# Three score banks and one transpose bank in PSUM, with one more product per body

## The edit

The eight PSUM banks are dealt anew: `sc_ps` has three banks for scores instead of two, `et_ps` one for transposed embeddings instead of two. A product then waits for the copy three products before it, and a front for the copy of the front just before it. From body 26 on, the fourth gap has nine products instead of eight, 23 in a body instead of 22, so 40 products leave the tail (332 instead of 372). The passes over the table are cut anew for this; there are 468 loads instead of 452. `FILLS` gets a second tuple for odd bodies, equal to the first.

```diff
+SCORE_BANKS = 3
 FILLS = (
-    (10, (1, 3, 2, 8, 1, 4)),
-    (18, (1, 3, 2, 8, 2, 6)),
-    (22, (1, 3, 2, 8, 1, 4)),
-    (26, (1, 3, 2, 8, 2, 6)),
+    (10, (1, 3, 2, 8, 1, 4), (1, 3, 2, 8, 1, 4)),
+    (18, (1, 3, 2, 8, 2, 6), (1, 3, 2, 8, 2, 6)),
+    (22, (1, 3, 2, 8, 1, 4), (1, 3, 2, 8, 1, 4)),
+    (26, (1, 3, 2, 9, 2, 6), (1, 3, 2, 9, 2, 6)),
 )
@@ PASSES: (tiles of users, first piece, end)
-    ((2,), 0, 12),
-    ((2, 3), 12, 38),
-    ((2, 3), 76, 94),
-    ((2, 3, 4), 94, 98),
-    ((3, 4), 0, 12),
-    ((3, 4), 38, 64),
-    ((3, 4, 5), 64, 76),
-    ((4, 5), 12, 38),
-    ((4, 5, 6), 76, 77),
-    ((5, 6), 0, 12),
-    ((5, 6), 38, 64),
-    ((5, 6), 94, 98),
-    ((4, 5, 6), 77, 78),
-    ((4, 5, 6, 7), 78, 94),
-    ((6, 7), 12, 38),
-    ((6, 7), 64, 76),
-    ((7,), 0, 12),
-    ((7,), 38, 64),
-    ((7,), 76, 78),
-    ((7,), 94, 98),
+    ((2,), 0, 16),
+    ((2, 3), 16, 38),
+    ((2, 3), 76, 98),
+    ((3,), 0, 4),
+    ((3, 4), 4, 16),
+    ((3, 4), 38, 72),
+    ((3, 4, 5), 72, 76),
+    ((4, 5), 0, 4),
+    ((4, 5), 16, 38),
+    ((4, 5), 76, 90),
+    ((4, 5, 6), 90, 98),
+    ((5, 6), 4, 16),
+    ((5, 6), 38, 60),
+    ((6, 7), 0, 1),
+    ((5, 6, 7), 60, 72),
+    ((6, 7), 1, 4),
+    ((6, 7), 16, 38),
+    ((6, 7), 72, 90),
+    ((7,), 4, 16),
+    ((7,), 38, 60),
+    ((7,), 90, 98),
@@ gaps_of
-    return next((gaps for first, gaps in reversed(FILLS) if i >= first), (0,) * GAPS)
+    return next((gaps[i % 2] for first, *gaps in reversed(FILLS) if i >= first), (0,) * GAPS)
@@ build
-        et_ps = [ps(f"et_ps{n}", [P, 512]) for n in range(2)]
-        sc_ps = [ps(f"sc_ps{n}", [P, 512]) for n in range(2)]
+        et_ps = ps("et_ps", [P, 512])
+        sc_ps = [ps(f"sc_ps{n}", [P, 512]) for n in range(SCORE_BANKS)]
@@ TensorE: product, front
-                if n >= 2:
-                    pe.wait_ge(copied, n - 1)
-                nc.tensor.matmul(sc_ps[n % 2][:, 0:cols(q, c)], final_t[:, m * P:(m + 1) * P],
+                if n >= SCORE_BANKS:
+                    pe.wait_ge(copied, n - SCORE_BANKS + 1)
+                nc.tensor.matmul(sc_ps[n % SCORE_BANKS][:, 0:cols(q, c)], final_t[:, m * P:(m + 1) * P],
-                if use >= 2:
-                    pe.wait_ge(et_copied, use - 1)
+                if use >= 1:
+                    pe.wait_ge(et_copied, use)
                 for n, t in enumerate(chunk_tiles(c)):
-                    done = nc.tensor.transpose(et_ps[use % 2][:, n * P:(n + 1) * P], emb[f % EMBS][:, t, 0:HID], ident)
+                    done = nc.tensor.transpose(et_ps[:, n * P:(n + 1) * P], emb[f % EMBS][:, t, 0:HID], ident)
@@ ScalarE: copy_score, copy_front
-                                     sc_ps[n % 2][:, 0:cols(q, c)], ACT.Copy).then_inc(copied, 1)
+                                     sc_ps[n % SCORE_BANKS][:, 0:cols(q, c)], ACT.Copy).then_inc(copied, 1)
-                                     et_ps[use % 2][:, 0:P * len(t)], ACT.Copy).then_inc(et_copied, 1)
+                                     et_ps[:, 0:P * len(t)], ACT.Copy).then_inc(et_copied, 1)
```

## The program it belongs to

```python
item_emb = emb_table[seq]                       # 1024 x 200 x 128
u = item_emb @ s_w + s_b                        # as 4 capsules of 128
for _ in range(3):
    c = softmax(where(mask == 0, -10000, capsule_b), axis=capsules)
    v = squash(einsum('bks,bksd->bkd', c, u))
    capsule_b = capsule_b + einsum('bksd,bkd->bks', u, v)
w = softmax(einsum('bd,bkd->bk', last_item, v), axis=-1)
final = einsum('bk,bkd->bd', w, v)
score = final @ emb_table.T                     # 1024 x 100000, the output
```

## The kernel as it stood

| | |
|---|---|
| time, median of 3 | 2464.78 us (2463.72 to 2466.28) |
| the profiled execution's own time | 2463.58 us |
| its span | 2461.8 us |
| busy: PE, PEld, DVE, ACT, POOL | 2269.5, 1252.4, 1415.6, 1187.5, 1529.4 us |
| score products L414, two matmuls each | 3044 records, 1469.0 us busy, mean 605 ns |
| copies of scores L548 | 1568, 933.1 us, mean 596 ns |
| copies of transposed embeddings L564 | 448, 242.9 us, mean 548 ns |
| chain that ended last | PE 66%, POOL 23%, issue 8% |
| moved by DMA | 755.60 MB, mean 307 GB/s |

### One profiled run, no edit

One profiled execution on the slowest core, in us unless ns is written; L12 is line 12 of the kernel. 1 busy time (PEld: TensorE's weight loads), 2 busy tenths in 40 slices (PEclk: granted clock), 3 DMA queues, 4 the chain that ended last, 5 costly groups with the idle time before them and its releaser, 6 DMA issues.

```text
span 2461.8 us, 48702 instructions
## 1 busy us (share of the span) xinstructions
PE 2269.5 (92%) x18533; PEld 1252.4 (51%) x18533; DVE 1415.6 (58%) x4105; ACT 1187.5 (48%) x2210; POOL 1529.4 (62%) x1609
## 2 busy tenths in 40 slices
PE   3565579999999999999999999999999999999999
PEld 2444455555555555555555555555555554333333
DVE  4667676666667676666666666767666675000000
ACT  1111124444554455555555555555555554666665
POOL 7777777777777777777777777777777760000000
PEclk9667689999999999999999999999999999999999
DMA  5111139999999999999999899988999999989998
GB/s 178 53 53 53 53 129 363 360 369 372 321 322 375 371 329 331 326 350 355 328 329 323 304 328 326 324 306 299 323 325 326 329 346 360 406 332 415 417 417 349
DMA packets 230424, 755.60 MB, mean 307 GB/s; under 512 B 45744, under 2 KB 46000, under 8 KB 230192
## 3 DMA queue, kind: packets, MB, share of 16 engines
q1 hardware_dynamic: 178992, 647.52, 69.6%
q0 software_dynamic: 51200, 104.96, 13.5%
HBM read 342.70 MB, written 409.60 MB: 306 GB/s over the span
## 4 chain that ended last, share of the span: by engine, by line
PE 66%; POOL 23%; issue 8%; DVE 2%; DMA 1%; ACT 0%; ACTq 0%; DVEq 0%
PE sc_ps L414 46%; POOL emb L398 23%; PE a_ps L440 5%; PE l_ps L456 5%; PE et_ps L430 4%; PE a_ps L510 2%; PE a_ps L498 1%; PE a_ps L444 1%; PE b_ps L514 1%; PE b_ps L504 1%; PE a_ps L495 1%; DMA emb<-table,idx 1%; PE l_ps L469 0%; DVE plain L653 0%; ACT stage L548 0%
## 5 line engine op out<-in xcount | busy, mean ns | idle before, releaser
L398 POOL DMA_INDIRECT emb<-table,idx x1600 | 1528.5, 955 | 488.6 <-issue 486.3
L414 PE MATMUL sc_ps<-tab,final_t 128*128 128x512 f32 x3044 | 1469.0, 605 | 2.4 <-ACT stage L548 2.3
L548 ACT ACTIVATE stage<-sc_ps 128x512 f32<-128x512 f32 x1568 | 933.1, 596 | 732.8 <-PE sc_ps L414 731.2
L414 PEld LDWEIGHTS sc_ps<-tab,final_t 128*128 128x128 f32 x3044 | 502.6, 189 | 585.5 <-ACT stage L548 335.5
L564 ACT ACTIVATE emb_t<-et_ps 128x512 f32<-128x512 f32 (+1 forms) x448 | 242.9, 548 | 401.9 <-PE et_ps L430 401.6
L430 PE MATMUL et_ps<-const,emb 128*128 128x128 f32 x1600 | 256.9, 281 | 84.8 <-DMA emb<-table,idx 74.7
L430 PEld LDWEIGHTS et_ps<-const,emb 128*128 128x128 f32 x1600 | 192.8, 143 | 257.9 <-issue 164.9
L653 DVE TENSOR_REDUCE plain<-emb_t 128x16 f32<-128x512 f32 x384 | 263.4, 686 | 58.4 <-ACT emb_t L564 45.5
L440 PE MATMUL a_ps<-emb,cpad 128*32 128x129 f32 x6144 | 210.3, 288 | 3.9 <-DVE cpad L613 3.5
L456 PE MATMUL l_ps<-emb_t,q_pads 128*8 128x192 f32 x4096 | 194.3, 346 | 0.0
L440 PEld LDWEIGHTS a_ps<-emb,cpad 128*32 128x32 f32 x6144 | 180.0, 116 | 17.8 <-issue 10.3
(11 more groups left out here) (80 smaller groups left out, 1464.0 us busy)
## 6 DMA issues: line engine op xcount, KB each, us to landing
scores<-stage SPq DMA_DIRECT2D x776, 512.0 KB
tab<-table_t SPq DMA_DIRECT2D x436, 512.0 KB
emb<-table,idx POOLq DMA_INDIRECT x1600, 3.8
emb<-table_t SPq DMA_DIRECT2D x12, 512.0 KB, 7.7
scores<-stage SPq DMA_DIRECT2D x8, 336.0 KB
tab<-table_t SPq DMA_DIRECT2D x4, 336.0 KB
idx<-index SPq DMA_DIRECT2D x1, 787.5 KB, 4.5
w_sb<-w SPq DMA_DIRECT2D x1, 256.0 KB, 4.8
```

The costliest lines, as they stand in the source:

```text
L398: pool.indirect_dma_start(emb[b][:, t, 0:HID], None, table, bass.IndirectOffsetOnAxis(ap=idx[:, f, t:t + 1], axis=0),).then_inc(gathered[b ...
L414: nc.tensor.matmul(sc_ps[n % 2][:, 0:cols(q, c)], final_t[:, m * P:(m + 1) * P], home(u)[:, c * COLS:c * COLS + cols(q, c)], start=True, s ...
L548: nc.scalar.activation(stage[store % STAGES][:, c * COLS:c * COLS + cols(q, c)], sc_ps[n % 2][:, 0:cols(q, c)], ACT.Copy).then_inc(copied, 1)
```

## A guess before measuring

TensorE was taken to bound the bodies from the 26th on and the tail, with the DMA engines limiting the tail's gain. 2465 + 32 (bodies) - 48 (tail) = 2449 us, range 2432 to 2466.

## Timing with the edit

The kernel needs nearly the same time, 0.47% less.

The changed kernel takes 2453.35 us (median of 6, 2449.94 to 2456.55) against 2463.8 us for the kernel before (median of 6, 2462.61 to 2466.28), measured beside it: a ratio of 0.9953, 95% interval 0.9942 to 0.9963. It is about 10 us faster, inside the range and 4 us above the predicted 2449. The profiled execution took 2454.12 us, its span is 2452.3 us.

A forecast was written before the change was run, and what follows sets the result against it.

The forecast's parts named there:

- The pace of products: Bodies' runs and tail: a third score bank brings a product from 0.935 to 0.86 us; nine instead of eight cost +0.34 us.
- The shorter runs: Shorter runs of products in a body: the third score bank takes an estimated 0.25 us off each body.
- The single transpose bank: Fronts in the bodies: one transpose bank makes rounds of 1.56 us instead of 1.30, three rounds costing 0.78 us a body.
- The bodies: The 37 bodies that still have a front: +0.87 us each, about +32 us in all.
- The tail: Tail, 332 products instead of 372: 48 us less; DMA engines need 302 us at 417 GB/s, TensorE 286.
- The way to a slower time: Tail: DMA engines fall behind early at 417 GB/s, 1.0 us per product, 332 us of tail, 2479 us; slower 0.10.

## Review

### Why the prediction was right in sum, and where its terms missed

**Main cause.** The third score bank makes the kernel faster. With two banks a product waited for the copy of the one two before it, at 0.935 us a product; with three it takes 0.858. Added alone to a kernel that already had one transpose bank, it took 34.9 us off (2484.04 to 2449.18), some two thirds of it in the bodies and one third in the tail. Two things eat most of that. The bank that it is taken from costs 19.5 us: with a single transpose bank and nothing else changed, the kernel took 2484.04 us against 2464.5. And moving 40 products from the tail into the bodies brings nothing: without it, with the new banks, the kernel took 2449.18 us, with it 2453.35, and with the old banks it cost 10 us (2474.68).

**The pace of products, and what hid it: right.** The prediction took 0.86 us a product from one that stands alone between transposes; 0.858 was measured in the run of nine, 7.72 us, so the run of nine in the fourth gap cost 0.32 us over the old run of eight, 0.34 forecast. It was not to be seen in TensorE's busy share, which read as 99 to 100% in the tail with two banks: waits shorter than the pipeline count as busy. It was to be seen in the distance between copies and in weight loads that waited for ScalarE (146.6 us in the tail).

**The shorter runs: mis-sized.** The prediction took 0.25 us off a body for the third bank's effect on them. The run of three fell from 2.67 to 2.58 us and the pairs stayed at 1.79 and 1.81, so it was 0.10 us. A pair holds no product two behind another one of the same run; only the longer runs got shorter.

**The single transpose bank: right mechanism, twice too large.** The prediction charged 0.78 us in a body, from rounds of 1.56 us where the old took 1.30. The first round took 1.44 or 1.49 us, the two behind it 1.41 and 1.40, 0.38 more than before for all three. The copy started 0.67 us behind its transposes instead of 0.76, and the next transposes 0.14 us behind the copy's end instead of 0.2.

**The bodies: 28 us later, 32 forecast.** A typical body went from 31.56 to 32.18 us, 0.62 where 0.87 was forecast; 0.32 - 0.10 + 0.38 is 0.60. Over the 37 bodies from body 27 to body 63 that is 22.9 us; 1.6 were lost up to body 26, the first that has a ninth product. The rest, about 3.5 us, no term of the prediction had: TensorE paused three times, for 1.48, 1.72 and 1.16 us, and the bodies around these pauses took 33.85, 34.27 and 33.82 us. So it is partly luck that 28 lies so near to 32: two terms missed in opposite ways, and pauses filled up the sum.

**The tail: right limit, but not in force throughout.** The forecast was 48 us less, 37.5 were measured. It argued that the DMA engines, at 417 GB/s already, would stop the tail at 302 us where TensorE alone would need 286. They did for the greater part: with 74 loads of the tail left out, and all else kept, the part behind the last body fell from 326.2 to 292.7 us and the waits for stores from 93.5 us to 0.6. The step that missed is the choice of the larger of two totals. 302 us supposed 417 GB/s throughout, but the two limits take turns. Between 2200 and 2216 us, where hardly a load was issued, TensorE set the pace at 0.858 us a product and the DMA engines were asked for no more than 360 and 319 GB/s; in the last 16 us they moved 329 and 192. So the mean was 404 GB/s, and 127.50 MB took 315 us. The two misses, 4 us too much in the bodies and 10 too little in the tail, partly cancel, and the start was 2463.8 us and not 2465; that the sum fell only 4 us from the result is partly luck.

**The way to a slower time: its mechanism came, its price did not.** The rival had the DMA engines at 417 GB/s and a tail of 332 us, at 1.0 us a product. They did not pass 417 GB/s, but 332 products took about 317 us (326.2 less some 9 for the end of the last body and the last store, an estimate from the kernel without the tail's loads, where 292.7 us held 332 x 0.855 = 284), 0.96 us each. It had charged every product of the tail with the traffic of a reloaded table; the 24 pieces already in buffers needed none.

**Why the moved products bring nothing.** With three banks, a product in a body costs 0.80 us (32.18 against 31.38). In the tail 40 fewer products saved 26.2 us (352.4 to 326.2), 0.66 us each and not 0.86. That fits a tail in which a product is paid by the bytes of its store while the loads stay: 20 stores of 0.52 MB are 25 us at 417 GB/s, by estimate. The two kernels' times differ by less than their intervals tell apart, so only the absence of a gain is shown, not a loss. That the 16 more loads of the new passes bear on it is possible; it was not run apart.

The Trainium skill (DMA: Bandwidth & Descriptors, Where 436 GB/s comes from) puts the ceiling of the 16 SBUF ports that the DMA engines go through at 435 GB/s. The trace agrees as far as 417 GB/s, which no kernel here passed in a long stretch. The same section says that transfers between HBM and SBUF are held to about 358 GB/s per core; the 417 here are just such transfers, loads and stores mixed and with one core at work, so for this case the measurement decides.

### What to carry to other kernels

Read the pace of a stream from the distance between starts and set it beside the same operation where it stands alone: TensorE at 100% busy still had 8% to give (0.935 to 0.858 us a product), by one more output bank. Before work is moved or sped up, price it at the next limit, here the DMA engines at 417 GB/s: where the old kernel showed a share of 1.03 with no store wait, a faster TensorE gained nothing (105 copies in 100 us before, 102 after). Price it stretch by stretch, for the larger of two totals is too short where the limits take turns. And when a bank is taken from another stream, price the chain that this closes: write, copy, write again, against the work that lies between.

### What the runs showed of the hardware

Most bodies of a kernel agree within 0.2 us, but the six kernels other than the one before each had two or three pauses of TensorE behind body 26, of 0.9 to 3.9 us, that no wait for a buffer explains; the kernel before had none (one profiled execution each). In the kernel with the new banks and the old schedule one body took 36.98 us instead of 31.35. TensorE stood still in the midst of a weighted sum, with 42 of 48 matmuls of a kind done, and no releaser shows:

```profile
1837.08 0.44 PE L441 MATMUL a_ps<-emb,cpad 128*32 128x129 f32 x3 [3.93 <-issue]
```

All 16 pauses have one thing in common, and it points at the instructions themselves. The DMA queue q8 brings instructions, 16 KB at a time and some 86 times between 880 and 2100 us, and each pause ended 0.95 to 1.62 us after such a transfer had landed. In the pause above the transfer was under way from 1834.76 to 1835.70 us, when TensorE had already stood still for 1.6 us. The DMA view of 1833 to 1837 us has it:

```profile
q8 instruction: 1, 0.02, 1.5%
```

So TensorE probably waited for its next instructions. Why the transfers came late in these kernels, and not in the kernel before, stays open. The pauses add up to 4.4 us in the changed kernel's trace and to 7.1 us in that with the old schedule, which is as large as the difference between the two, and they may be why the times of a kernel spread over 7 us here (2449.94 to 2456.55) where the kernel before spreads over 4.
